# Five of eight gate spreads as pairs of 64-row products on the two row halves of the array

## The diff under test

Steps 2, 3, 4, 5 and 7 make their two products of 64 rows instead of 128: that for the first token from rows 0 to 63 of `gate_c` (blocks 0 to 3, of which three count) on the upper row half of the array, that for the second token from rows 64 to 127 (blocks 4 to 7, parts 1, 2, 0, 1) on the lower. A second 0/1 matrix, `spread_low`, picks the three parts in the lower rows. VectorE builds it in the setup, with one more reduction and one more copy, and TensorE waits for it before its first iteration. The remaining steps 0, 1 and 6, and the order of the work, stay.

```diff
+TILED_SPREADS = (2, 3, 4, 5, 7)
...
+        spread_low = sb("spread_low", [P, N_E, C], BF16)
...
             nc.vector.tensor_copy(spread[:, :, :], spread_over(row_is[:, :], C)).then_inc(s_setup_v, 1)
+            dve.wait_ge(s_setup_v, 4)
+            nc.vector.tensor_reduce(row_is[C:P, :], ident[C:P, C:C + PARTS * g16].rearrange("p (n e) -> p e n", e=g16),
+                                    AX.X, ALU.add).then_inc(s_low, 1)
+            dve.wait_ge(s_low, 1)
+            nc.vector.tensor_copy(spread_low[C:P, :, :], spread_over(row_is[C:P, N_E:g16], C)).then_inc(s_low, 1)
...
             pe.wait_ge(s_setup_done, 1)
+            pe.wait_ge(s_low, 2)
...
                     wait(pe, s_z, G_STEPS * q + k)
-                    mm(g_ps[p], sel, gate_c[n][:, HALF * hb:HALF * hb + HALF], start=True, stop=True
-                       ).then_inc(s_g, 1)
+                    if k in TILED_SPREADS:
+                        rows = slice(C * p, C * p + C)
+                        half = spread_low[rows, 2 * a:2 * a + 2, :].rearrange("r e c -> r (e c)") if p else sel[rows, :]
+                        mm(g_ps[p], half, gate_c[n][rows, HALF * hb:HALF * hb + HALF], start=True, stop=True,
+                           tile_position=(C * p, 0)).then_inc(s_g, 1)
+                    else:
+                        mm(g_ps[p], sel, gate_c[n][:, HALF * hb:HALF * hb + HALF], start=True, stop=True
+                           ).then_inc(s_g, 1)
```

More of the change, by code:

```diff
@@ L224, in build @@
         s_gate_tr = sem("s_gate_tr")
+        s_low = sem("s_low")
         s_setup_done = sem("s_setup_done")
```

## The program it belongs to

```python
router_probs = softmax(x @ router_w + router_b)
top_p, top_i = top_k(router_probs, 2)
top_p = top_p / sum(top_p, axis=-1, keepdims=True)
expert_out = einsum('bnd,edc->bnec', x, expert_w) + expert_b
gathered = take_along_axis(expert_out, top_i[..., None], axis=2)
return einsum('bnk,bnkc->bnc', top_p, gathered)
```

## Baseline

| | |
|---|---|
| time, median of 3 (lowest to highest) | 1352.72 us (1351.84 to 1353.35) |
| the profiled execution's own time | 1351.79 us |
| its span | 1350.0 us |
| PE busy | 1209.4 us, 90% |
| DVE busy | 1101.0 us, 82% |
| POOL busy | 687.0 us, 51% |
| ACT busy | 588.8 us, 44% |
| chain that ended last | PE 79%, DVE 6%, issue 6%, POOL 5% |
| gate spreads (L1245), records | 420 of 512, 381 ns each |
| spreads' share of the chain | 8% |

### Profiler output for the unedited kernel

The page is one execution under the profiler, slowest core; times in us unless marked ns, Lnnn a source line. Parts: engine busy times, 40 slices in busy tenths (PEclk is TensorE's granted clock), DMA queues, the critical chain, the costliest instruction groups (busy, mean ns, idle before and its releaser), DMA issues.

```text
span 1350.0 us, 19274 instructions
## 1 busy us (share of the span) xinstructions
PE 1209.4 (90%) x6382; PEld 602.8 (45%) x6474; DVE 1101.0 (82%) x2317; ACT 588.8 (44%) x1094; POOL 687.0 (51%) x675
## 2 busy tenths in 40 slices
PE   1688999999999999999999999999999999885244
PEld 1333444444544554444444554454544444442123
DVE  2478888888888888888889898898998998974764
ACT  1334444554444444444555545444544555523210
POOL 2345455555555555555555555555555554543254
PEclk9799999999999999999999999999999999999557
DMA  2010122122222122221112222222222111123700
GB/s 54 16 32 16 47 54 53 42 57 63 63 63 61 50 63 63 63 63 47 50 45 63 64 63 63 53 58 63 63 63 56 52 43 39 48 78 95 149 25 16
DMA packets 208848, 74.94 MB, mean 56 GB/s; under 512 B 138573, under 2 KB 208269, under 8 KB 208749
## 3 DMA queue, kind: packets, MB, share of 16 engines
q1 hardware_dynamic: 207469, 72.10, 20.9%
q0 software_dynamic: 1024, 1.57, 0.4%
q10 hardware_dynamic: 256, 0.03, 0.0%
HBM read 22.84 MB, written 50.86 MB: 55 GB/s over the span
## 4 chain that ended last, share of the span: by engine, by line
PE 79%; DVE 6%; issue 6%; POOL 5%; ACT 2%; SPq 1%; DMA 0%; POOLq 0%; DVEq 0%; ACTq 0%
PE banks L1154 36%; PE banks L1256 15%; PE banks L1128 13%; PE banks L1245 8%; PE banks L1289 1%; PE banks L1192 1%; DVE z_pair L780 1%; PE banks L1206 1%; PE banks L1230 1%; PE banks L1218 1%; POOL hat_tiles L482 1%; POOL hat L414 1%; POOL hat L422 1%; DVE ln_var L735 1%; POOL out_x L495 1%
## 5 line engine op out<-in xcount | busy, mean ns | idle before, releaser
L1154 PE MATMUL banks<-pair_tiles,conv_w 128*128 128x512 f32 x1260 | 590.7, 591 | 4.6 <-DVE pair_tiles L767 3.5
L780 DVE TENSOR_TENSOR z_pair<-banks,pair_tiles 128x1024 f32<-128x1024 f32 x256 | 312.5, 1221 | 81.9 <-PE banks L1245 80.0
L1154 PEld LDWEIGHTS banks<-pair_tiles,conv_w 128*128 128x128 f32 x1260 | 219.1, 192 | 162.3 <-issue 146.6
L1256 PE MATMUL banks<-z_pair,expert_pair_w 128*64 128x512 f32 x1024 | 241.3, 602 | 0.2 <-DVE z_pair L780 0.2
L434 POOL TENSOR_TENSOR rl<-rl,rs 128x128 f32<-128x128 f32 x32 | 13.0, 406 | 376.8 <-DVE rs L851 376.8
L735 DVE TENSOR_REDUCE ln_var<-square 128x16 f32<-128x1024 f32 x128 | 155.2, 1212 | 39.9 <-ACT square L533 38.1
L422 POOL TENSOR_TENSOR hat<-hat,ln_rstd 128x1024 f32<-128x1024 f32 x64 | 121.7, 1902 | 79.0 <-DVE ln_rstd L748 79.0
L560 ACT ACTIVATE pair_tiles<-banks 64x512 f32<-64x512 f32 x256 | 151.3, 591 | 18.2 <-PE banks L1128 12.2
L1245 PE MATMUL banks<-gate_c,spread 128*128 128x512 bf16 x420 | 133.2, 381 | 16.1 <-DVE z_pair L780 9.7
L422 POOL TENSOR_TENSOR hat_tiles<-hat_tiles,ln_rstd 128x1024 f32<-128x1024 f32 x64 | 121.6, 1901 | 15.3 <-DVE ln_rstd L748 15.2
L538 ACT ACTIVATE ln_dev<-ln_var,eps 128x16 f32<-128x16 f32 x128 | 39.4, 308 | 203.8 <-DVE ln_var L735 203.8
(11 more groups left out here) (187 smaller groups left out, 1498.2 us busy)
## 6 DMA issues: line engine op xcount, KB each, us to landing
pair_tiles<-in_x SPq DMA_DIRECT2D x32, 512.0 KB, 4.1
out_x<-x_t SPq DMA_DIRECT2D x32, 512.0 KB, 3.3
kept_rows<-x_t SPq DMA_DIRECT2D x64, 256.0 KB, 4.6
kept_rows<-hat SPq DMA_DIRECT2D x64, 256.0 KB, 3.4
pair_tiles<-in_L_ffn_weight SPq DMA_DIRECT2D x1, 2080.0 KB
conv_w<-in_L_conv_W SPq DMA_DIRECT2D x4, 80.0 KB, 2.5
bias_rest<-in_L_ffn_expert_b ACTq DMA_DIRECT2D x16, 2.0 KB
conv_w<-in_L_conv_W SPq DMA_DIRECT2D x4, 64.0 KB, 2.5
```

The source lines that it names most:

```text
L780: nc.vector.tensor_tensor(z_pair[k % Z_BUFS][:, :, :], banks[:, 2:4, :], pair_tiles[:, at:at + 2, HALF * hb:HALF * hb + HALF], ALU.mult).t ...
L1154: last = mm(conv_ps[l][:, :, lo:hi], conv_w[l][:, tap, :], src[:, :, lo + d:hi + d], start=(i == 0), stop=(i == len(SHIFTS) - 1))
L1256: mm(ffn_ps[hb][C * p:C * p + C, :], expert_pair_w[:, a, :], z_pair[k % Z_BUFS][:, p, :], start=False, stop=(a == EPAIRS - 1), skip_group_ ...
```

## A guess before measuring

TensorE was taken to bound the loop: 1.07 us saved less 0.70 us of layout changes, net 0.37 us an iteration, 32 times, 12 us, less two, gave 1343 us, range 1331 to 1356.

## Measured

Run time went down by 0.81%.

The changed kernel takes 1341.82 us, the median of four runs (1340.2 to 1342.67), against 1352.51 us before: a ratio of 0.9919 (95% interval 0.9902 to 0.9936), 10.7 us less. The profiled execution has a span of 1340.9 us.

What follows compares the result with a forecast made beforehand.

Steps and rivals of the forecast that it cites:

- TensorE bounds the loop, so what it saves is kept: Loop: TensorE busy 35.84 of 36.00 us, VectorE 32.43 us, so TensorE savings per iteration are kept up to about 3.5 us.
- Two products of 0.215 us become one time 0.215 us: Tiled spread steps: row halves run side by side, saving 0.215 us a step, five times an iteration, 1.07 us.
- Each tiled step adds one change of layout, 0.14 us by the pieces around the experts: Five tiled spreads: changes per iteration rise from eight to thirteen, at 0.14 us each, adding 0.70 us.
- row halves, column halves and the router's tiles count as three layouts: TensorE array: a tiled spread shares no layout with experts or router beside it, so each of five adds one change.
- The way to the other side: Tiled steps: weight loads wait for the layout change; at 0.25 us each, five cost 1.25 us, giving 1358 us; slower 0.17.
- Two us taken off for lost overlap and the two setup instructions: Whole launch: two us deducted from the 12 us gain for lost overlap and the setup's two VectorE instructions.
- 12 us by the iterations: Loop: net saving of 0.37 us an iteration, 32 times, 12 us.

## Review

### Why the prediction was right, and one term for another reason

The kernel was forecast to end at 1343 us and ended at 1341.82 us. **The main cause is that, with TensorE setting the pace, the two products of a tiled spread run side by side on the row halves, which saves 0.212 us a step, while each step adds one change of the array's layout at 0.13 us; the 0.08 us left, five times an iteration, makes the loop 12.1 us shorter between the second pair of rows and the last, and the launch 10.7 us.** With both products put on one row half, so that only the changes of layout were left, the kernel took 1372.4 us.

*TensorE bounds the loop, so what it saves is kept.* Right: in one iteration TensorE's busy time fell from 36.51 to 36.15 us and the iteration from 36.67 to 36.26 us, while VectorE's work stayed at 33.0 us. VectorE still has 3.3 us to spare, and did not become the limit.

*Two products of 0.215 us become one time 0.215 us.* Right: putting the two on one row half lengthened the iteration by 1.06 us, 0.212 us for each of five steps. In the trace of the changed kernel the two start together. Its timeline (start in us, length in us, engine, line, operation), the router, a step behind it and the convolution after that:

```profile
688.75 0.18 PEld L1201 LDWEIGHTS banks<-pair_tiles,router_sb 64*32 64x32 f32 x16 [0.81 <-issue]
688.75 0.66 PE L1201 MATMUL banks<-pair_tiles,router_sb 64*32 64x256 f32 x16
...
689.35 0.09 PEld L1257 LDWEIGHTS banks<-gate_c,spread 64*128 64x128 bf16 x1 [0.41 <-issue]
689.35 0.09 PEld L1257 LDWEIGHTS banks<-gate_c,spread_low 64*128 64x128 bf16 x1
689.35 0.39 PE L1257 MATMUL banks<-gate_c,spread 64*128 64x512 bf16 x1
689.35 0.39 PE L1257 MATMUL banks<-gate_c,spread_low 64*128 64x512 bf16 x1
...
689.67 0.30 PEld L1163 LDWEIGHTS banks<-pair_tiles,conv_w 128*128 128x128 f32 x2 [0.23 <-issue]
689.67 1.11 PE L1163 MATMUL banks<-pair_tiles,conv_w 128*128 128x504 f32 x2
```

Both products and both weight loads begin at 689.35. The Trainium skill (TensorE: Matmul & The Clock Gate, Measured speedup vs the span model) counts about 4 ns of issue overhead for each further tile; the trace agrees: in its 160 tiled steps the second product starts 3 to 5 ns after the first.

*Each tiled step adds one change of layout, 0.14 us by the pieces around the experts.* Right, and a little too dear: 0.13 us by the run without overlap, 0.65 us an iteration in five steps. Each of the five tiled steps stands next to experts, the router or the logits, which have left the whole-array layout anyway, so that one change is added and not two; this makes the sum positive. With the tiling at the other three steps, between whole-array products on both sides, two changes are added to each step, by these prices 0.26 us against 0.212 us saved, and the kernel took 1355.8 us, 3.6 us more than before. That row halves, column halves and the router's tiles count as three layouts was a guess from the chain of before; in the chain of after the experts still pay 1.87 us for eight records and the router 0.59 us though a tiled step stands right before or behind them. The Trainium skill (TensorEngine Tiling, Key Properties) says that a change of tiling mode, unlike a change of tile within one mode, drains the engine; the 0.13 us agrees with that.

*The way to the other side: the weight loads cannot be placed ahead of the change, and five changes cost more than the overlap saves.* The premise holds in the rows above: the loads of the step start with its products at 689.35, and the convolution's first load with the convolution at 689.67. Where no change lies between, the load comes ahead. The timeline of the kernel before, at the same place:

```profile
695.25 0.11 PEld L1245 LDWEIGHTS banks<-gate_c,spread 128*128 128x128 bf16 x2 [0.41 <-issue]
695.26 0.61 PE L1245 MATMUL banks<-gate_c,spread 128*128 128x512 bf16 x2
...
695.49 0.41 PEld L1154 LDWEIGHTS banks<-pair_tiles,conv_w 128*128 128x128 f32 x2
695.70 1.01 PE L1154 MATMUL banks<-pair_tiles,conv_w 128*128 128x504 f32 x2
```

There the convolution's load stands at 695.49, 0.21 us before its product. The price does not hold: at 0.13 us, all included, it stays under 0.212 us, not the 0.25 us that this way needed. How much of the 0.13 us is the weight load and how much the emptying of the array was not tried.

*Two us taken off for lost overlap and the two setup instructions.* From 12 us by the iterations this left 10 us, against 10.7 us measured. The size was near by luck: the step named the wrong places. Of the overlap almost nothing is lost, 0.212 us saved of 0.215 us. The two setup instructions cost nothing that shows. VectorE's timeline of the changed kernel:

```profile
3.73 0.20 DVE L703 TENSOR_REDUCE row_is<-ident 64x16 f32<-64x48 f32 x1
3.97 0.42 DVE L706 CAST spread_low<-row_is 64x512 bf16<-64x512 f32 x1
10.38 0.23 DVE L709 CAST bias_part<-bias_rest 128x128 bf16<-128x128 f32 x1 [6.00 <-DMA bias_rest<-in_L_ffn_expert_b]
```

Both fall into a wait for a load that lasts 6.00 us. The difference lies at the two ends of the pipeline. From the router's first product for the second pair of rows to that for the last pair, the profiled executions take 1084.99 us before (83.47 to 1168.46) and 1072.87 us after (84.45 to 1157.32), 12.1 us less. Ahead of this stretch the execution of after is 1.0 us longer, behind it 2.0 us, so that the two spans, 1350.0 and 1340.9 us, differ by 9.1 us only. In the wind-down, eight convolution records in a row take 3.38 us in the chain of before:

```profile
1225.28 3.38 PE banks L1154 x8
```

and 4.80 us in that of after:

```profile
1213.96 4.80 PE banks L1163 x8
```

Busy times of the stretches around them, before:

```profile
core 0: us, PE busy (x) PEld busy (x) DVE busy (x) ACT busy (x) POOL busy (x), PEclk, DMA share, GB/s
1224.00:1229.00 5.00, 4.78 (x21) 2.90 (x22) 2.51 (x3) 0.07 (x1) 1.32 (x2) 1.00 0.35 100
```

and after:

```profile
core 0: us, PE busy (x) PEld busy (x) DVE busy (x) ACT busy (x) POOL busy (x), PEclk, DMA share, GB/s
1212.00:1219.00 7.00, 6.37 (x20) 3.62 (x21) 2.52 (x3) 0.48 (x1) 2.12 (x2) 0.76 0.46 123
```

The granted clock is 1.00 before, the level of 2.4 GHz, and 0.76 in the mean after, a part of the stretch at 1.2 GHz. What TensorE did ahead of it is the same in both: it idled 0.89 us, ran the logits for 0.67 us, and idled 0.97 us until ScalarE had copied them. The eight records differ by 1.4 us. The first ten convolution records of the launch take 7.45 us against 6.74 us, another 0.7 us: they start 0.83 to 1.01 us apart at first, five times before and seven times after, and later 0.42 us apart. That is a step by two, as between the two levels, but the granted clock is shown at 1.00 in both; this is not explained. Whether the change brings either, or the executions just differ in it, stays open. With both products on one row half the eight records of the wind-down took 3.38 us as before and the first ten 7.48 us; with the tiling at the other three steps they took 3.38 and 7.06 us.

### What to carry to other kernels

Packing two half-height products on the array's row halves saves one product's length, here 0.212 us, but a layout that its neighbours do not share costs a change, here 0.13 us each. Count the changes before and after for every place: beside work that has already left the whole-array layout one is added and the trade is worth 0.08 us, between whole-array products two are added and it loses 0.03 us. Read such a trade from sums over a whole iteration, since a part of the price shows in the piece behind the packed one.

### What the runs showed of the hardware that was not expected

A change of layout costs about the same going in and coming out. In the run that tiled the other three steps, one of them between convolution and transposes, that step takes 0.32 us where its columns need 0.215 us, 0.11 us for one change, and the transposes behind it 1.02 instead of 0.87 us, 0.15 us for the other. And two 64-row products on the same row half, in the run that took the overlap away, are not dearer than two of 128 rows behind the same neighbour: 0.54 us behind the experts there and in the kernel before, so the second weight load, into the half that was computing, added nothing that the chain shows.
